# Joining the value matmuls of a pair of heads into one run in the second and third attention

**Trace summary.** How to read it: one execution, slowest core, us unless ns; L and a number is a source line. 1 busy time by engine, 2 the same in 40 slices (tenths; PEclk the granted TensorE clock), 3 DMA queues, 4 the chain that set the end, 5 groups by cost and what they waited for, 6 DMA issues and landing times.

```text
span 1359.7 us, 24469 instructions
## 1 busy us (share of the span) xinstructions
PE 1233.1 (91%) x7856; PEld 818.1 (60%) x7856; DVE 883.2 (65%) x2093; ACT 657.5 (48%) x1132; POOL 364.3 (27%) x525
## 2 busy tenths in 40 slices
PE   6899989999998988788788988999999898989987
PEld 3577767777776866534343444888888544444434
DVE  4768777785777689586868683233333687877733
ACT  3366646665664646134343446544543244444442
POOL 2144424434442645022222222000000022222210
PEclk9799999999999989689898998999999699999999
DMA  4000000000000004512121200000002221313001
GB/s 125 1 1 2 1 0 0 0 0 0 0 0 3 14 12 106 140 51 51 39 61 37 63 1 1 1 1 0 0 0 56 46 67 36 83 29 97 10 1 31
DMA packets 51979, 39.69 MB, mean 29 GB/s; under 512 B 13220, under 2 KB 49488, under 8 KB 51920
## 3 DMA queue, kind: packets, MB, share of 16 engines
q1 hardware_dynamic: 51136, 38.66, 10.9%
q0 software_dynamic: 784, 0.28, 0.2%
HBM read 28.78 MB, written 9.44 MB: 28 GB/s over the span
## 4 chain that ended last, share of the span: by engine, by line
PE 70%; DVE 14%; issue 8%; SPq 2%; DMA 2%; ACT 2%; DVEq 1%; POOL 0%; POOLq 0%; ACTq 0%
PE values L846 9%; PE scores L808 8%; PE values L832 8%; PE values L1107 7%; PE work L772 7%; PE work L780 7%; PE scores L804 5%; DVE MX L1539 3%; PE work L781 3%; PE scores L811 2%; PE work L1119 2%; PE work L1121 2%; PE work L1120 2%; PE work L948 2%; PE scores L809 1%
## 5 line engine op out<-in xcount | busy, mean ns | idle before, releaser
L1539 DVE TENSOR_REDUCE MX<-work 128x1 f32<-128x512 f32 (+2 forms) x576 | 269.3, 504 | 109.3 <-PE work L781 106.0
L1287 ACT ACTIVATE PS<-scores 128x512 f32<-128x512 f32 x320 | 185.6, 599 | 224.8 <-PE scores L804 224.2
L704 POOL TENSOR_TENSOR PL<-full,PH 128x512 fp32r<-128x512 f32 x160 | 207.2, 1295 | 308.9 <-ACT PH L1263 308.3
L715 POOL TENSOR_SCALAR_AFFINE_SELECT PS<-PS 128x256 f32<-128x256 f32 (+1 forms) x320 | 118.4, 374 | 432.5 <-ACT PS L1287 432.0
L846 PE MATMUL values<-PS,VS 128*32 128x512 f32 (+3 forms) x1024 | 182.4, 462 | 1.6 <-POOL PS L715 1.4
L1262 ACT ACTIVATE full<-scores 128x512 f32<-128x512 f32 x160 | 95.6, 597 | 152.8 <-PE scores L811 150.9
L780 PE MATMUL work<-KS,QS 72*128 72x512 bf16 (+3 forms) x512 | 146.2, 327 | 22.3 <-DVE MX L1539 12.2
L781 PE MATMUL work<-maskb,identb 128*128 128x128 bf16 x768 | 162.9, 236 | 0.0
L804 PE MATMUL scores<-QS,KS 108*128 108x512 bf16 (+3 forms) x512 | 129.3, 317 | 6.1 <-ACT VS L1268 4.3
L1850 DVE SCALAR_TENSOR_TENSOR latent<-values,ge,latent 128x128 f32<-128x128 f32 x128 | 36.1, 344 | 132.6 <-PE values L1107 132.6
L1585 DVE RECIPROCAL sums<-sums 128x128 f32<-128x128 f32 x128 | 120.8, 944 | 0.0
(11 more groups left out here) (186 smaller groups left out, 2408.8 us busy)
## 6 DMA issues: line engine op xcount, KB each, us to landing
QS<-q_pieces SPq DMA_DIRECT2D x96, 96.0 KB
KS<-k_pieces SPq DMA_DIRECT2D x96, 96.0 KB
k_pieces<-piece SPq DMA_DIRECT2D x40, 128.0 KB, 2.4
q_pieces<-piece SPq DMA_DIRECT2D x24, 128.0 KB, 2.4
W<-in_w SPq DMA_DIRECT2D x1, 2048.0 KB
out<-X SPq DMA_DIRECT2D x4, 256.0 KB, 2.3
X<-in_x SPq DMA_DIRECT2D x1, 768.0 KB, 7.9
small<-in_w_small SPq DMA_DIRECT2D x1, 640.0 KB, 5.7
```

The source lines that it names most:

```text
L704: nc.gpsimd.tensor_tensor(PL[:, n % P_RING, :], full[:, n % FULL_RING, :], PH[:, n % P_RING, :].bitcast(F32), ALU.subtract).then_inc(s.low ...
L715: nc.gpsimd.affine_select(blocks, blocks, [[0, blocks.shape[1]], [1, P]], ALU.is_ge, nought, base=0, channel_multiplier=-1).then_inc(s.cau ...
L1287: nc.scalar.activation(PS[:, n % PS_RING, :], st[n % ST_BANKS][:, :], ACT.Exp, scale=HD_S ** -0.5).then_inc(s.probs.sem, 1)
L1539: last = v.tensor_reduce(MX[:, g % 2, i, h % GROUP:h % GROUP + 1], src[:, c:c + w], AX_X, ALU.max, negate=True)
```

**Old kernel.**

| What | Value |
|---|---|
| time, median of 3 | 1361.76 us |
| the profiled execution | 1362.44 us, span 1359.7 us |
| PE busy over the span | 1233.1 us (91%) |
| DVE busy over the span | 883.2 us (65%) |
| ACT, POOL busy | 657.5 us (48%), 364.3 us (27%) |
| share of the chain that ended last | PE 70%, DVE 14%, issue 8% |
| value matmuls, L846 | x1024, 182.4 us busy, idle before 1.6 us |
| exponential of a tile, L1287 | x320, mean 599 ns |
| clearing of a tile, L715 | x320, mean 374 ns |

**Reference program.**

```python
scores = jnp.einsum('bqhd,bkhd->bhqk', q, k) / math.sqrt(hd)
scores = jnp.where(causal, scores, ...)
probs = jax.nn.softmax(scores, axis=-1)
attn = jnp.einsum('bhqk,bkhd->bqhd', probs, v).reshape(Bb, Tt, d) @ Wproj
```

**Change tried.** The 16 records of a pair are issued in one run at the step at which the last 4 were issued, in the same order, behind one wait for the fifth cleared tile. The count of the semaphore on which ScalarE waits for free slots of PS becomes one per pair in place of three.

```diff
-PV_GROUPS = 3
+PV_GROUPS = 1
 PV_CALLS = HEADS // 2 * PV_GROUPS
...
 PV_TILES = ((0, 1), (2, 3), (4,))
+PV_LAST = PAIR_TILES - 1
...
 def pv_call(n):
 
-    return PV_GROUPS * (n // PAIR_TILES) + (0, 0, 1, 1, 2)[n % PAIR_TILES]
+    return n // PAIR_TILES
...
 def pv_blocks(call):
 
-    p, k = call // PV_GROUPS, call % PV_GROUPS
-    at = [[(n % PS_RING, *block) for block in small_tile(n)] for n in (PAIR_TILES * p + t for t in PV_TILES[k])]
-    return [block for blocks in zip(*at) for block in blocks]
+    order = []
+    for tiles in PV_TILES:
+        at = [[(n % PS_RING, *block) for block in small_tile(n)] for n in (PAIR_TILES * call + t for t in tiles)]
+        order += [block for blocks in zip(*at) for block in blocks]
+    return order
...
 def pv_step(call):
 
-    return PAIR_TILES * (call // PV_GROUPS) + PV_TILES[call % PV_GROUPS][-1] + LAG
+    return PAIR_TILES * call + PV_LAST + LAG
...
             def small_values_of(s, b, call):
 
-                p, k = call // PV_GROUPS, call % PV_GROUPS
-                pe.wait_ge(s.causal.sem, s.causal.at(b, PAIR_TILES * p + PV_TILES[k][-1] + 1))
+                pe.wait_ge(s.causal.sem, s.causal.at(b, PAIR_TILES * (call + 1)))
                 for slot, h, j, c, w in pv_blocks(call):
```

**Effect.** Change in run time: +4.5%.

The changed kernel takes 1423.22 us (median of four runs, 1420.72 to 1425.11) beside 1361.35 us before: 1.0451 times, 95% interval 1.0429 to 1.0474. It is 62 us slower. The prediction had the side right (slower) and the size wrong: it gave 22 us, in a range that ended at 1394.

The account below looks back on a forecast made before the run. TensorE was taken to carry the chain, with VectorE once in ten steps at the transpose of the maxima. Transposes 20 us (joining's saving taken off) plus batch ends 7, less 5: about +22 us, 1384 us, range 1366 to 1394.

Parts of the forecast that it names:

- the side: Whole kernel: slower, with chance 0.80, by about 22 us net; faster 0.14, within 0.2% 0.06.
- The price of a transpose at full clock: At transposes of the maxima: the step ends 0.93 us later; a group loses about 0.7 us, 20 us over all.
- The saving by joining: Value matmuls where TensorE sets the pace: one run instead of three removes some 0.25 us of switching per pair of heads.
- The end of a batch: At a batch's end: the run waits for the last tile's exponential and clearing, some 0.9 us, eight times, 7 us.
- The groups in which VectorE prepares the next batch: There VectorE sets the pace already and the transpose gives less away: about 5 us off the loss.

**Why the prediction had the side right and the size wrong.**

The prediction gave 22 us more; the change cost 62 us, 1423.22 us beside 1361.35. Each transpose of the row maxima is a point at which TensorE waits for VectorE. A "stretch" below is the time from one such transpose of a batch to the next; in the first stretch of a batch VectorE also prepares the next batch, and the "end" goes from the last transpose to the output product.

**Main cause.** The joined run of every second pair stands behind a transpose of the row maxima, for which TensorE must wait for VectorE, and two of its three parts had stood ahead of it and filled that wait. With the same runs of 16 issued ahead of the transpose the kernel took 1377.73 us, 1.0137 times the kernel before, in place of 1423.22 us and 1.0451 times: the place of the run, not the joining, carries 43 of the 62 us. TensorE's idle time over the program rose from 126.6 to 183.7 us.

**What it did to the clock, which the prediction left out.** The idle ahead of a batch's third and fourth transposes went from about 0.3 to about 1.6 us. Behind such an idle the granted clock often fell to 0.50 for some microseconds, and a run of values took 4.04 us in place of 2.28. The second and third stretches, in which TensorE sets the pace, measured 13.8 to 15.1 and 12.5 to 14.2 us in those batches of the third attention that have another batch behind them, where they had been 12.2 to 12.5 and 12.1. With six filler matmuls in the idle ahead of the second and later transposes of a batch, nothing else changed, the third stretches became 12.5 us at full clock throughout, the second and third together 10.8 us shorter, and the kernel took 1408.93 us, 1.0371 times the kernel before. That is 11 to 14 us less (by ratios or medians), where length and clock had told 13 for these stretches. The first stretches hold another 22.6 us of time below full clock by the same count (1 - granted clock, times length). That part was not isolated: with fillers in the places of the moved runs the mean clock was 0.958, as high as before, but the kernel still took 1414.51 us, 1.0411 times the kernel before.

**The price of a transpose at full clock: too high, and near the measured growth by luck.** The prediction held that the work of VectorE could move forward by only 0.79 us, that the long run then follows, and that a group of ten steps so loses about 0.7 us, 20 us over all transposes. The direction was right and VectorE's pace was read rightly; at clock 1.00 such a group, a third stretch, went from 12.11 to about 12.5 us, 0.4 us. Over the 14 second and third stretches that price was some 4 us too high. They grew by 18.6 us all the same, but 13 of these are time below full clock, for which the prediction had no term.

**The saving by joining: there, and larger than predicted.** The prediction took 0.25 us for a pair. Where only the pairs that do not surround a transpose were joined, a stretch with one joined run went from 12.1 to 11.6 us; with both its pairs joined and the run ahead of the transpose, to 11.26 us. That is about 0.4 to 0.5 us for a pair, and TensorE's busy time in a stretch fell from 11.84 to 10.98 us.

**The end of a batch: a third of its size.** The prediction priced the wait for the last tile's exponential and clearing at 0.9 us, eight times. That term held: with only the last pair of each batch back in three runs the kernel took 1414.64 us, less than with all pairs joined by 7 us by the ratios and 8.6 by the medians. The timeline after shows the wait itself:

```profile
709.94 0.41 POOL L718 TENSOR_SCALAR_AFFINE_SELECT PS<-PS 128x256 f32<-128x256 f32 x1 [4.43 <-ACT PS L1289]
710.50 0.41 POOL L718 TENSOR_SCALAR_AFFINE_SELECT PS<-PS 128x256 f32<-128x256 f32 x1 [0.15 <-ACT PS L1289]
...
710.96 2.35 PE L848 MATMUL values<-PS,VS 128*32 128x512 f32 x16 [0.92 <-POOL PS L718]
```

The end from the last transpose to the output grew by 2.7 us, though, and all eight ends by 23.5 us. The rest is the run of the last pair but one: 2.28 us in place of 0.56 stand between the last transpose and the last scores, and the end went back to 7.99 us where both last pairs had three runs.

**The groups in which VectorE prepares the next batch: the wrong sign.** The prediction took 5 us off, since VectorE sets the pace there already and the transpose would give less away. These first stretches grew by 30.5 us, the largest part. In the third attention VectorE was busy for 14.89 of the 15.98 us of one before, so that idle time of VectorE lengthens it, and a long run of values gives VectorE nothing to reduce: only three banks hold products for it. What VectorE waited for in that stretch before (us in total, times, longest):

```profile
DVE MX L1539 <- PE work L781: 0.4, 1, 0.4
```

and after, in the same batch:

```profile
DVE MX L1537 <- PE work L784: 3.9, 2, 2.1
DVE H L1928 <- PE work L775: 0.2, 1, 0.2
DVE MX L1541 <- PE work L784: 0.2, 1, 0.2
```

The two waits of 3.9 us in all stand behind the stretch's two runs of values, which began at 1182.87 and 1193.26 us. The stretch grew by 4.3 us. With only its second pair joined it still took 19.37 us against 15.98 before, and with the run ahead of the transpose 19.80 us: in the third attention the run costs time wherever it stands. In the second attention it does not: with the run ahead of the transpose the first stretches of its batches with another behind them took 18.4 to 18.6 us, less than the 20.0 to 20.7 of before; there the run delayed the first transpose of a batch instead, by about 3 us. How this starving and the clock share the 30.5 us stays open. By the granted clock 22.6 us are below full clock, but the clock also falls in idle time that the starving makes, and not all of it comes back as time: with the fillers ahead of the second and later transposes, the first stretches had some 13 us less below full clock and were 7 us shorter in the profiled runs.

**What to carry to other kernels.**

Before joining short runs of an engine, see what each of them had filled: the part that stood ahead of a wait on another engine filled idle time, and behind that wait it costs time of its own (1.7 us more at each batch's end here, 0.4 us for a group of ten steps at full clock, once the saving by joining is taken off). Read this for each kind of stretch by itself: one joined run saved 0.5 us where TensorE set the pace, and lengthened by over 3 us the stretches of the third attention in which VectorE was busy nearly throughout. If an idle of TensorE grows, count the clock as well: where TensorE set the pace, length times granted clock told, ahead of the run with fillers, about what they would bring back.

**What the hardware showed unexpectedly.**

An idle of 1.58 us ahead of a transpose was followed by a clock of 0.50 in one stretch and of 1.00 in another with the same instructions. Length times granted clock of a stretch was nearly constant (12.2 to 12.7 us for the second stretch in all batches after that have another behind them, at clocks from 0.82 to 0.90), so that the lower clock stretched it in full. Joining the three runs of a pair shortened a stretch by about twice what the chain's lengths alone had suggested: 0.4 to 0.5 us for a pair instead of 0.25.
